# A block's product and transposes moved between the halves of a group's sums in a graph network kernel

**Trace summary.** How to read it: one execution, slowest core, us unless ns; L and a number is a source line. 1 busy time by engine, 2 the same in 40 slices (tenths; PEclk the granted TensorE clock), 3 DMA queues, 4 the chain that set the end, 5 groups by cost and what they waited for, 6 DMA issues and landing times. The chain is left out here.

```text
span 3129.8 us, 63626 instructions
## 1 busy us (share of the span) xinstructions
PE 2392.8 (76%) x17775; PEld 1893.2 (60%) x17775; DVE 1961.7 (63%) x5997; ACT 816.2 (26%) x1904; POOL 1682.8 (54%) x1779
## 2 busy tenths in 40 slices
PE   8788888887466556656667665677777699999998
PEld 6454444444455555545555554556666488888887
DVE  3688888886655555567888886788888421111222
ACT  3466676775000000001111111111111321111100
POOL 0677666661577777767777774777777300000000
PEclk9899999998677787778898887899989799999999
DMA  7898778772233333334444442443344222323332
GB/s 239 253 274 255 238 234 237 237 238 83 80 109 111 110 110 111 109 90 120 123 128 129 129 127 76 123 121 119 116 122 122 79 94 94 105 95 104 105 121 88
DMA packets 185889, 435.23 MB, mean 139 GB/s; under 512 B 43235, under 2 KB 89689, under 8 KB 185817
## 3 DMA queue, kind: packets, MB, share of 16 engines
q0 software_dynamic: 93184, 272.74, 29.7%
q1 hardware_dynamic: 89034, 158.35, 15.7%
q10 hardware_dynamic: 3600, 3.28, 0.3%
HBM read 390.51 MB, written 43.70 MB: 139 GB/s over the span
## 5 line engine op out<-in xcount | busy, mean ns | idle before, releaser
L834 POOL DMA_INDIRECT gath<-h_table,idx_slot x1248 | 1226.3, 983 | 371.4 <-issue 348.3
L1394 PE MATMUL banks<-onehot,gath 128*128 128x128 f32 x4992 | 799.6, 327 | 561.8 <-DMA gath<-h_table,idx_slot 531.9
L1394 PEld LDWEIGHTS banks<-onehot,gath 128*128 128x128 f32 x4992 | 741.9, 235 | 626.1 <-DMA gath<-h_table,idx_slot 472.7
L1597 PE MATMUL banks<-gath,misc 128*128 128x256 bf16 x1875 | 515.4, 275 | 0.0
L1597 PE MATMUL banks<-acc,misc 128*128 128x256 bf16 x2500 | 417.8, 276 | 8.6 <-DVE gath L2277 3.2
L2130 DVE TENSOR_SCALAR gath<-w_qkv 128x400 bf16<-128x400 f32 x800 | 281.5, 422 | 0.0
L1597 PEld LDWEIGHTS banks<-acc,misc 128*128 128x128 bf16 x2500 | 243.4, 98 | 49.0 <-DVE gath L2277 13.6
L832 POOL DMA_INDIRECT rh<-kv_table,idx_slot x208 | 216.9, 1043 | 99.0 <-issue 53.8
L832 POOL DMA_INDIRECT gath<-kv_table,idx_slot x208 | 213.4, 1026 | 95.1 <-issue 58.5
L1922 DVE TENSOR_SCALAR onehot<-iota_f,rel,ew_pad 128x128 f32<-128x128 f32 x832 | 225.0, 358 | 33.2 <-DVE x_rows L2105 19.0
L2013 DVE TENSOR_TENSOR acc<-acc,banks 128x256 f32 x156 | 64.7, 415 | 272.5 <-PE banks L1394 263.5
(11 more groups left out here) (239 smaller groups left out, 3400.2 us busy)
## 6 DMA issues: line engine op xcount, KB each, us to landing
misc<-counts SPq DMA_DIRECT2D x75, 800.0 KB, 4.3
counts<-misc SPq DMA_DIRECT2D x25, 800.0 KB, 3.8
gath<-h_table,idx_slot POOLq DMA_INDIRECT x1248
rh<-in_dst_rows SPq DMA_DIRECT2D x106, 128.0 KB
w_qkv<-in_ef_t SPq DMA_DIRECT2D x106, 128.0 KB
q_win<-q_table SPq DMA_DIRECT2D x210, 64.0 KB
rh<-mask_dram SPq DMA_DIRECT2D x424, 8.0 KB
kv_table<-onehot SPq DMA_DIRECT2D x25, 256.0 KB, 2.2
```

The costliest lines, as they stand in the source:

```text
L834: pool.indirect_dma_start(row_slot[:, k, t, :], None, source, row_index).then_inc(gath_done[k][t // HALF], 16)
L1394: last = nc.tensor.matmul(banks[:, 3 * k + c, 0:P], row_slot[:, k, t, c * P:(c + 1) * P], onehot[:, k, t, :], start=(t == 0), stop=(t == T ...
L1597: last = nc.tensor.matmul(banks[:, slot, 0:D], c_slot[:, slot, c, :], parts[n % 2][j][:, c, :], start=(c == 0 and j == 0), stop=(c == NB - ...
```

**Timings so far.**

- median of 3 runs (lowest to highest): 3138.39 us (3123.34 to 3140.68)
- the profiled execution, its time: 3131.74 us
- its span: 3129.8 us
- TensorE clock granted, mean share of full: 0.892
- busy TensorE, VectorE, GpSimd, ScalarE: 76%, 63%, 54%, 26%
- passes by the gathers of `h_table` (L834): 801.7 to 2459 us

**Computes.**

```python
# GCN, layer 1
h = x
for _ in range(2):
    msg = segment_sum(norm[:, None] * h[src], dst, N)
    h = 0.5 * msg + 0.5 * x
x = layernorm(x + relu(h) @ W1.T + b1)
# SAGE, layer 2
agg = segment_sum(x[src] * eweight, dst, N)
h_neigh = agg / maximum(deg, 1)[:, None]
x = layernorm(x + concatenate([h_neigh, x], -1) @ W2.T + b2)
```

**Change tried.** In SAGE the block's product is issued between the two halves of the second group's sums, and VectorE's normalisation of the block ahead of adding these sums. In GCN2 the turning back of the block is issued between the halves, and the product stays behind them. GCN1 keeps its order.

```diff
--- before.py
+++ after.py
@@ -1382,11 +1382,16 @@
                     last.then_inc(win_done, 1)
 
                 def group_sums(q, g, k, i):
+                    half_sums(q, g, k, i, 0)
+                    half_sums(q, g, k, i, 1)
+
+                def half_sums(q, g, k, i, part_no):
                     h = pass_no(q)
-                    pe.wait_ge(oh_ready, g + (NG * h + 1))
-
-                    pe.wait_ge(evac_done, g + (NG * h + 1))
-                    for t in range(TG):
+                    if part_no == 0:
+                        pe.wait_ge(oh_ready, g + (NG * h + 1))
+
+                        pe.wait_ge(evac_done, g + (NG * h + 1))
+                    for t in range(part_no * HALF, (part_no + 1) * HALF):
                         half, t_half = t // (TG // 2), t % (TG // 2)
                         if t_half == 0:
                             gathered(pe, k, half, i, h)
@@ -1395,6 +1400,8 @@
                                                     start=(t == 0), stop=(t == TG - 1))
                         if t == TG // 2 - 1:
                             last.then_inc(half_read, 1)
+                    if part_no == 0:
+                        return
                     last.then_inc(grp_done, 1)
                     if q == PASS_GCN1:
 
@@ -1543,9 +1550,13 @@
                         turn_rows(q, b)
                         if q in BUILDS and (not static or i <= last_strips):
                             strip(q, i - 1, 1)
-                        group_sums(q, i * 2 + 1, 1, i)
+                        half_sums(q, i * 2 + 1, 1, i, 0)
+                        if q == PASS_SAGE:
+                            product(q, b)
                         turn_back(q, b)
-                        product(q, b)
+                        half_sums(q, i * 2 + 1, 1, i, 1)
+                        if q != PASS_SAGE:
+                            product(q, b)
                         if q in BUILDS and (not static or i < last_strips):
                             strip(q, i, 0)
 
@@ -2234,8 +2245,11 @@
                             prepare(q, i * 2 + 2, 0, i + 1)
                         if builds:
                             strip_onehots(q, i, 1)
+                        if q == PASS_SAGE:
+                            norm_step(q, b)
                         add_sums(q, i * 2 + 1, 1)
-                        norm_step(q, b)
+                        if q != PASS_SAGE:
+                            norm_step(q, b)
 
                     start = chain_total(chain)
                     size = LINKS[q]
```

**Effect.** About level: a run takes 0.26% less time than it did.

| | before | after |
|---|---|---|
| median, 18 runs each | 3134.43 us | 3123.46 us |
| lowest to highest | 3116.79 to 3142.74 us | 3115.93 to 3133.03 us |
| ratio of the runs, 95% interval | | 0.9974 [0.9962, 0.9987] |
| span of the profiled execution | 3129.8 us | 3124.4 us |

By the ratio of the runs the change takes off 8 us, between 4 and 12. The forecast was 4 us, counted from the 3138.39 us of three runs; the kernel before, over 18 runs, has 3134.43 us.

What follows compares the result with a forecast made beforehand. GpSimd's gathers were taken to bound the GCN2 and SAGE loops, which keep their time. Savings of 0.9 us at GCN2's end and 3.1 us at SAGE's, together 4 us, gave 3134 us, between 3122 and 3145.

Steps and rivals of the forecast that it cites:

- the GpSimd gathers set the pace of both loops: GCN2 and SAGE loops: 1248 gathers at 983 ns each set the pace, so the loops should keep their time.
- the later addition of the sums: SAGE loop: adding the second group's sums after the normalisation is not yet waited for two groups of gathers later.
- The strongest way to slower: SAGE blocks: staging and following sums wait for the later addition, about 3 us in some 22 blocks, 66 us; slower 0.05.
- the end of SAGE: After SAGE's last gathers: without normalisation between addition and staging, staging starts near 2465.5 instead of 2468.59, saving 3.1 us.
- the end of GCN2: After GCN2's last gathers: transposes and a copy are done before the second half's sums end, saving 0.9 us.

**Why the prediction was right in its direction and small in its size.**

Right: the GpSimd gathers set the pace of both loops, so moving TensorE work into waits inside them gives nothing there. The gathers cost 983 ns each before and after, the two loops together last 1083.2 and 1083.1 us, and GpSimd spends 258.1 and 258.0 us of them outside its gathers. The moved product ran between the halves, and 2.03 us of waiting for gathered rows were left behind it.

Right: the later addition of the sums costs nothing. The strongest way to slower was that staging waits for it in every block, 66 us in all. In SAGE the addition now comes behind the normalisation, and the next block is still staged while TensorE is at the next group's sums.

Right in mechanism, too small in size: the end of SAGE, where the blocks run as a chain and product and normalisation left it. This is the main cause of the measured gain. From the start of the last gather to the counted stage it takes 28.8 us before and 22.7 us after, 6.1 us less, where the prediction had 3.1 us. It took 22.7 us as well with the SAGE part of the change alone, and with that part only in SAGE's last iteration; it took 28.9 us with the GCN2 part alone, and 28.1 us with the whole change but for SAGE's last iteration.

The step that failed: the prediction had no term for TensorE's clock at this end. What it did count came true: from the start of the addition to the staging it is 0.78 us instead of 3.98 us, 3.2 us less for the 3.1 us forecast. The other 2.9 us are 0.8 us in the last sums (2.05 instead of 2.87 us) and 2.1 us in the chain behind the staging, whose dense products take 1.03 and 1.13 instead of 1.91 and 2.07 us. Before, TensorE is idle for 3.6 us ahead of the last sums, and the granted clock behind it is 0.62, and 0.54 a little later, near the 1.2 GHz level; after, products fill 1.8 us of that gap and the clock stays at 1.00, 2.4 GHz. In all six profiles with the old order in SAGE's last iteration the last sums were slow (2.87 to 3.66 us); with the new order they took 2.05 us in four of five and 3.00 us in the fifth. At equal clock the reordering is worth 2.4 us: the 3.2 us held a product at the low clock, so 3.7 of the 6.1 us are clock. That part is not sure to come: in two of the five profiles with the new order the clock fell at some point of this end, and the end took 25.0 us. What decides it there stays open.

Right in mechanism too: 0.9 us at the end of GCN2, from transposes and a copy that are now done before. The end, from the start of the last gather to SAGE's first gather, took 30.5 us before and 29.5 us after; over all profiles it took 27.5 to 29.5 us in the five with the turning back moved there and 29.9 to 30.6 us in the six without, 1.4 us apart in the mean. The clock hides where the gain lies. In the profile of the changed kernel the product starts as soon as the sums end, but runs for 1.91 us instead of 1.16 us, and from the end of the last sums to SAGE's first gather it is 23.3 us instead of 22.9; the last sums are shorter, 2.59 instead of 3.79 us. With the GCN2 part alone it is 23.4 us; in the other three profiles with the turning back moved it is 21.7 to 21.9 us, against 22.9 to 23.2 us in the six without.

The sum: 4 us forecast, 8 us measured with an interval of 4 to 12. The two ends account for 7.1 us between the two profiled executions, whose spans differ by 5.4 us, since the work ahead of GCN2, which the change leaves alone, took 1.7 us longer in the second. With the one-hots that scatter the runs left out, the change was worth 5.0 us by medians, 4.2 by means, interval 0.6 to 7.9. In absolute time there was some luck: the forecast of 3134 us started from a median of 3138.39 us that further runs brought down to 3134.43 us, and the measured 3123.46 us is 1.5 us above the lower end of the stated range, 3122 us.

What stays open is whether anything comes from the iterations before SAGE's last. With the whole change but for that iteration the kernel was 6.3 us faster (interval 1 to 12), and with the scatter taken out 4.0 us (-1.3 to 9.3), while the ends in the two profiles are 2.6 and 4.1 us shorter. In the loops GpSimd spent the same time outside its gathers with the change made everywhere but in SAGE's last iteration and only there, 256.4 us in both, so no shorter wait of GpSimd is to be seen. Whether the order changes how long the gathers take, one profile of each kernel cannot tell.

**What to carry to other kernels.**

Where one engine sets the pace of a loop, work moved into the waits of another gives nothing until the pacing engine has finished; look for the gain in the chain behind its last instruction, and price that chain at both levels of TensorE's clock. A wait filled with small products can be worth more in clock than the work it took off the chain, 3.7 us beside 2.4 us here. When a change is switched on for one iteration alone, look in the timeline whether the switch reached it: in GCN2 it did not, as that iteration was inside a hardware loop. And before theories a few microseconds apart are put to the chip, find what scatters the runs: here the kernel without most of one set of VectorE's one-hots was 22 and 27.5 us faster, three times what the change brought, and scattered half as much.

**What the runs showed of the hardware.**

A gather by indirect DMA on GpSimd takes 0.95 us (median). Gathers that overlap VectorE's run of eight 128x400 `tensor_scalar` from fp32 to bf16 (2.78 us for the eight, 0.35 us each) take longer, but most of them only by about 0.1 us: in the kernel before 268 gathers of the two loops' 832 overlap such a run, and 6 of these take over 1.8 us. In the six profiles with all one-hots made it is 6 to 22 of 229 to 268, at 2.05 to 3.64 us. Every gather of over 1.8 us in the eleven profiles overlaps such a run, and ends 0.1 or 0.8 us behind the run's end. With these instructions made once per pass, 1 to 4 such gathers were left, the kernel before was 22 and in a second measurement 27.5 us faster than with all of them, and its executions scattered by 2.7 and 3.6 us (standard deviation) instead of 5.7 and 6.8. The Trainium skill, "SBUF — State Buffer", "Who interferes with whom", says that GpSimd shares a pair of ports with VectorE, that `tensor_scalar` can take the pair, and that whoever issues first has it for the whole instruction, while the other is blocked. The rows agree in part: a gather is held at times, but then to the end of the run of eight and not of one instruction, 3.07 us beside 2.78 and 0.35 us. What decides which gather is held is not shown.

TensorE's clock at a short chain of blocks depends on what the engine did before it. The chain of SAGE's last blocks took 22.7 or 25.0 us in the new order and 27.5 to 28.9 us in the old one, of which the order itself is 2.4 us, with the same instructions at 1.03 or 1.91 us. The length of the one wait just before does not decide alone: in the kernel before TensorE waited 2.01 us up to 2469.06 us and the granted clock behind it was 0.54; in the kernel after it waited 2.09 us up to 2472.02 us, having been at the high clock all along this end, and the clock stayed at 1.00.
